# Reordered attention steps, and zero rows written during attention instead of before the experts

**Trace summary.** The page is one execution under the profiler, slowest core; times in us unless marked ns, Lnnn a source line. Parts: engine busy times, 40 slices in busy tenths (PEclk is TensorE's granted clock), DMA queues, the critical chain, the costliest instruction groups (busy, mean ns, idle before and its releaser), DMA issues. The chain is left out here.

```text
span 1626.9 us, 40347 instructions
## 1 busy us (share of the span) xinstructions
PE 1389.1 (85%) x12384; PEld 919.4 (57%) x12385; DVE 1090.3 (67%) x2886; ACT 721.7 (44%) x1429; POOL 524.8 (32%) x653
## 2 busy tenths in 40 slices
PE   1799989998999889998898719999999999957775
PEld 1244545454554445454455318888888888845554
DVE  4566787777777878778864246566674555548886
ACT  1355556554555556555552214343434444412332
POOL 4212233323423243332321124444440000046662
PEclk9678899989899999999997559999999999977887
DMA  2200010110011010110000053333321111133331
GB/s 79 87 12 27 21 40 21 39 32 26 19 39 39 20 38 19 39 39 19 20 14 14 14 163 111 97 93 106 109 85 45 45 45 45 34 96 95 116 114 58
DMA packets 64492, 88.41 MB, mean 54 GB/s; under 512 B 7587, under 2 KB 52019, under 8 KB 64438
## 3 DMA queue, kind: packets, MB, share of 16 engines
q1 hardware_dynamic: 42566, 44.95, 9.0%
q0 software_dynamic: 10176, 31.47, 6.5%
q10 hardware_dynamic: 11696, 11.27, 2.0%
HBM read 56.70 MB, written 30.97 MB: 54 GB/s over the span
## 5 line engine op out<-in xcount | busy, mean ns | idle before, releaser
L439 ACT ACTIVATE prob<-s 128x512 f32<-128x512 f32 (+1 forms) x512 | 273.0, 545 | 255.5 <-PE s L884 144.2
L578 DVE TENSOR_REDUCE negm_x<-s 128x2 f32<-128x512 f32 x256 | 170.9, 681 | 68.8 <-PE s L854 67.8
L1397 DVE CAST hid_h<-hf 128x256 bf16<-128x256 f32 x312 | 104.2, 336 | 155.9 <-ACT hf L1332 153.9
L578 DVE TENSOR_REDUCE negm_c<-s 128x2 f32<-128x256 f32 (+1 forms) x256 | 138.3, 550 | 86.0 <-PE s L856 84.1
L1454 PE MATMUL hb<-nx_h,w_h 128*128 128x256 bf16 x624 | 171.6, 275 | 8.3 <-ACT hf L1332 5.4
L1332 ACT ACTIVATE hf<-hb,b 128x256 f32<-128x256 f32 x312 | 135.3, 474 | 95.6 <-PE hb L1454 76.1
L1469 PE MATMUL yb<-w_h,hid_h 128*128 x624 | 170.0, 272 | 8.0 <-DVE hid_l L1400 7.3
L1454 PE MATMUL hb<-nx_l,w_h 128*128 128x256 bf16 x624 | 171.3, 274 | 0.0
L1454 PE MATMUL hb<-nx_h,w_l 128*128 128x256 bf16 x624 | 171.2, 274 | 0.0
L1469 PE MATMUL yb<-w_h,hid_l 128*128 x624 | 170.0, 272 | 0.0
L1469 PE MATMUL yb<-w_l,hid_h 128*128 x624 | 170.0, 272 | 0.0
(11 more groups left out here) (289 smaller groups left out, 2963.1 us busy)
## 6 DMA issues: line engine op xcount, KB each, us to landing
wf<-in_fc POOLq DMA_DIRECT2D x28, 512.0 KB, 4.3
xt<-xs SPq DMA_DIRECT2D x39, 256.0 KB, 2.7
ys<-yt ACTq DMA_DIRECT2D x39, 256.0 KB, 2.2
ctxb<-in_ctx SPq DMA_DIRECT2D x16, 512.0 KB, 3.7
res<-in_x SPq DMA_DIRECT2D x16, 256.0 KB
u_d<-uo SPq DMA_DIRECT2D x16, 256.0 KB, 2.3
u<-u_d SPq DMA_DIRECT2D x16, 256.0 KB, 2.8
out<-out_t SPq DMA_DIRECT2D x16, 256.0 KB, 2.5
```

The source lines that it names most:

```text
L439: act.activation(prob[:, n % NPT, :, lo:S], s2[n % 2][:, :, lo:S], ACT.Exp).then_inc(p_full, 1)
L578: v.tensor_reduce(negm[k][:, qq, h0:h0 + 3:2], s1[n % 2][:, :, 0:keys], AX.X, ALU.max, negate=True).then_inc(s1_free, 1)
L1397: v.tensor_copy(hid[0][:, f, :], hf[:, f % NH, :]).then_inc(s_hi, 1)
```

**Starting point.**

- runs, us: 1627.3, 1621.61, 1612.25 (median 1621.61)
- the profiled execution, us: 1628.61 (span of its profile 1626.9)
- busy share of the span: PE 85%, PEld 57%, DVE 67%, ACT 44%, POOL 32%
- matmul busy in 500 to 700 us: PE 181.38 of 200 us, DVE 155.03 us, granted clock 1.00
- DMA over the span: 88.41 MB, mean 54 GB/s

**Task.**

```python
# for each of 16 sequences, 16 heads of width 16
x   = x + softmax(split(layernorm(x)) @ split(ctx[..., :256]).T + b + mask) @ split(ctx[..., 256:])   # "x" attention
nx  = layernorm(x);  q, k, v = split(nx @ Wqkv + bqkv)
x   = x + softmax(causal(q @ k.T / 4)) @ v @ Wo + bo                                                  # "c" attention
nx2 = layernorm(x)
g   = softmax(top2(nx2 @ gate_W))                 # two of eight experts a token
x   = x + sum_e g[e] * (gelu(nx2 @ fc1[e].T + b1[e]) @ fc2[e].T + b2[e])
...                                               # closing block: patch scan, fp8 product
```

**Modification.** Steps of VectorE, ScalarE and TensorE within a turn are moved, and the zeros behind the regions are written by the sync queue during attention: before each sequence's rows can get there, its 256-row window of all eight regions is filled (17 windows of 8 x 256 KB). The experts' block no longer writes zeros.

```diff
 # sync queue, attention
+            regions = xs[0:E * REGION, :].rearrange("(e r) d -> e r d", e=E)
+            def clean(i, before):
+                wait(sp, s_clean, before)
+                for e in range(E):
+                    sp.dma_start(regions[e, bass.ds(i * S, S), :].rearrange("(s p) d -> p s d", p=P),
+                                 empty[:].unsqueeze(1).broadcast_to((P, QT, D))).then_inc(s_clean, 16)
+            clean(0, 0)
+            clean(1, 16 * E)
             with sp.Fori(2, B) as b:
                 load_ctx(Turn(b, 2), 0)
+                clean(b, b * (16 * E))
+            clean(B, B * (16 * E))
 # GpSimd, r_scatter
                 passed(pool, RD, "placeu", t, lag)
+                pool.wait_ge(s_clean, (t.b(lag) + 1) * (16 * E))
 # ScalarE, between the rows
                 if c2:
-                    o_evac("c", t, 2)
+                    o_evac("c", t, 2, [0])
                 if c1:
                     evac_pairs(kt["c"], t, "c_kt0", 1, 0)
                     evac_pairs(qt["c"], t, "c_qt0", 1, 0)
                 if x:
                     evac_pairs(qt["x"], t, "x_m1", 0, 1)
+                if c2:
+                    o_evac("c", t, 2, [1])
 ...
-                    if c2 and n == 6:
+                    if c2 and n == 5:
                         c_at(t, 2)
 # VectorE, first row
-                    if r and n == 0:
-                        r_ends(t, 3)
 ...
-                    if c1 and n == 7:
+                    if r and 7 <= n < 10:
+                        r_place(t, 3, n - 7)
+                    if c1 and n == 9:
                         c_center(t, 1, xin[:, parity(t.b(1))], 2)
-                    if r and 8 <= n < 11:
-                        r_place(t, 3, n - 8)
 # VectorE, between the rows and second row
                 if c1:
-                    c_v(t, 1)
                     evac_pairs(kt["c"], t, "c_kt1", 1, 1)
                     evac_pairs(qt["c"], t, "c_qt1", 1, 1)
 ...
                 for n in range(STEPS):
                     if c1:
                         maxes("c", t, 1, n)
+                    if c1 and n == 0:
+                        c_v(t, 1)
 ...
+                    if c2 and n == 4:
+                        r_ends(t, 2)
+                    if x_next and n == 6:
+                        x_low(t, -1, "k")
+                    if c2 and n == 7:
+                        c_xp(t, 2)
                     if c2 and n == 8:
-                        c_xp(t, 2)
-                    if c2 and n == 9:
                         c_stats2(t, 2)
-                    if c2 and n == 10:
+                    if c2 and n == 9:
                         c_aggr2(t, 2)
-                    if x_next and n == 11:
-                        x_low(t, -1, "k")
-                    if x_next and n == 12:
+                    if x_next and n == 10:
                         x_low(t, -1, "q")
-                    if c2 and n == 13:
+                    if c2 and n == 12:
                         c_xh2(t, 2)
 # TensorE, between the rows and second row
                 if c2:
                     pv_quad("c", t, 2, STEPS // 2 - 1)
-                if c1:
-                    c_v(t, 1, 1)
                 if x:
                     scores_read("x", t, 0)
                 if c1:
                     k_pairs("c", t, 1)
                     q_pairs("c", t, 1)
                 if x:
                     m_pairs("x", t, 0)
+                if c1:
+                    c_v(t, 1, 1)
 ...
-                    if c2 and n == 5:
+                    if c2 and n == 4:
                         turn_over(att["c"], t, "c_at", 2, ...)
-                    if c2 and n == 7:
+                    if c2 and n == 6:
                         c_wo(t, 2)
 # experts: the zeros go
-        def pad(eng, experts):
-            eng.wait_ge(s_zero, 1)
-            eng.wait_ge(s_tab, FILLED)
-            for e in experts:
-                r = eng.value_load(pad_u[0:1, e:e + 1], min_val=e * REGION, max_val=e * REGION + B * S)
-                eng.dma_start(rows_of(xs, r, SLOTS), zeros[:].unsqueeze(1).broadcast_to((P, ST, D))).then_inc(s_padded, 16)
 ...
-            pad(sp, range(0, E // 2))
-            sp.wait_ge(s_padded, 16 * E)
             sp.wait_ge(s_tab, TABLE)
 ...
             act.activation(eg[:], keep["gap"][:], ACT.Exp).then_inc(s_eg, 1)
-            pad(act, range(E // 2, E))
```

More of the change, by code:

```diff
@@ L168, in attention_phase @@
         s_load, s_ctx, s_set = sem("a_load"), sem("a_ctx"), sem("a_pool_setup")
-        s_empty, s_x = sem("a_empty_rows"), sem("a_x")
+        s_empty, s_x, s_clean = sem("a_empty_rows"), sem("a_x"), sem("a_clean_rows")
         t_full, t_free = [sem(f"t_full{n}") for n in range(NBANK)], [sem(f"t_free{n}") for n in range(NBANK)]
@@ L285, in _ @@
             sp.wait_ge(s_empty, 16 * spare)
+            sp.wait_ge(s_clean, (B + 1) * (16 * E))
             sp.wait_ge(s_u, 16 * B)
@@ L376, in r_scatter @@
                 passed(pool, RD, "placeu", t, lag)
+                pool.wait_ge(s_clean, (t.b(lag) + 1) * (16 * E))
+                pool.sem_inc(s_seen[pool.engine], 1)
                 for k in range(TOPK):
@@ L439, in exps, with o_evac @@
                 act.activation(prob[:, n % NPT, :, lo:S], s2[n % 2][:, :, lo:S], ACT.Exp).then_inc(p_full, 1)
[L441 to L444, removed]
+            def o_evac(k, t, lag, parts=(0, 1)):
+                if 0 in parts:
+                    products_done(act, k, t, lag)
+                    t_wait_full(act, t, f"{k}_back1", lag, 1)
+                for n in parts:
                     last = act.activation(ot[k][:, 2 * n:2 * n + 2, :], ob[:, 2 * n:2 * n + 2, :], ACT.Copy)
-                last.then_inc(o_free, 1)
+                if 1 in parts:
+                    last.then_inc(o_free, 1)
             def c_high(t, lag, tt):
@@ L689, in r_ends @@
             def r_ends(t, lag):
+                t_wait_full(v, t, "r_cnt", lag, 1)
                 for tt in range(QT):
@@ L766, in turn @@
                         x_q(t, -1)
+                    if c2 and n == 4:
[4 more added lines that the diff above has]
+                        c_xp(t, 2)
                     if c2 and n == 8:
-                        c_xp(t, 2)
+                        c_stats2(t, 2)
                     if c2 and n == 9:
-                        c_stats2(t, 2)
-                    if c2 and n == 10:
                         c_aggr2(t, 2)
-                    if x_next and n == 11:
-                        x_low(t, -1, "k")
-                    if x_next and n == 12:
+                    if x_next and n == 10:
                         x_low(t, -1, "q")
-                    if c2 and n == 13:
+                    if c2 and n == 12:
                         c_xh2(t, 2)
@@ L1184, in expert_phase @@
     PARTS = (KD * F + FT * D) // CHUNK
-    FILLED, TABLE = 1, 17
+    TABLE = 16
     PEEL, LAST = 3, 2
@@ L1198, in expert_phase @@
         ex, ex7, row = sb("ex", [1, NTILE]), sb("ex7", [1, NTILE], U32), sb("row", [1, NTILE])
-        row_u, pad_u = sb("row_u", [1, NTILE], U32), sb("pad_u", [1, E], U32)
-        zeros = sb("zeros", [P, D])
+        row_u = sb("row_u", [1, NTILE], U32)
         s_plug, s_plug_out = sem("plug_steps"), sem("plug_stored")
@@ L1213, in expert_phase @@
         yb = [ctx.enter_context(nc.psum_tensor(f"yb{n}", [P, 512], F32)) for n in range(ST)]
-        s_b1, s_w, s_split, s_zero, s_padded = sem("b1_load"), sem("w_load"), sem("w_split"), sem("zeros_set"), sem("rows_padded")
+        s_b1, s_w, s_split = sem("b1_load"), sem("w_load"), sem("w_split")
         s_first, s_high0 = [sem(f"w_first{n}") for n in range(PARTS)], sem("w_first_high")
@@ L1288, in _ @@
         def _(pool):
-            pool.memset(zeros[:], 0.0).then_inc(s_zero, 1)
             def split_weights(e):
@@ L1352, in after @@
                 v.wait_ge(s_tab, count[0])
-            after(v.tensor_copy(pad_u[:], base[0:1, :]))
             after(v.memset(one8[:], 1.0))
```

**Forecast.** The prediction took TensorE to set the time in the attention turns. Its terms, 1621.6 - 19 - 8 - 8, summed to about 1587 us; it predicted 1588 us, between 1566 and 1607.

**After the run.** The kernel now needs 2.5% less time.

The changed kernel takes 1583.37 us (median of four runs, 1573.42 to 1584.98) against 1618.53 us before (median of four runs): 35.2 us less, a ratio of 0.975 (95% interval 0.971 to 0.979). Its profiled execution took 1584.15 us, with a span of 1582.5 us.

A forecast was written before the change was run, and what follows sets the result against it.

The forecast's parts named there:

- The stand of the query and key product for its bank: In attention's turns, the first such product waits 1.27 us until VectorE adds the counts; counting one step earlier wins 19 us.
- End rows, earlier low parts and a shorter stretch between the rows: In attention, end rows moving to the second row and these other moves win 0.5 us a turn, 8 us in all.
- The moved value copy gives back some of it: In attention, the value copy (0.69 us) now follows the first maximum and returns an unsized part of the 8 us.
- The zeros, 8 of 10 us at the experts' start: The first tile loads at 962.7 us, its table ready at 952.7; without zeros about 8 of 10 us are won.
- Writes of 34 MB in attention cost nothing: Zeros spread over attention meet DMA engines about a tenth busy, and no load there has little slack.
- The danger named, VectorE as the limit of the second row: In attention, 2.3 us more there lengthen each of 16 turns, giving 1650 us; chance of a slower kernel 0.04.
- TensorE's idle rest: In attention, TensorE is busy 181 of 200 us; the idle time, about 4 us a turn, can be won.
- The 2.3 us that VectorE's second row was to get: Work put into that row in attention, 2.3 us, lengthening every turn if VectorE limits the row.

**Why the prediction was right in the sum and wrong in its terms.**

The main cause of the 35.2 us is a shorter attention turn: at full clock it fell from 51.4 to 49.0 us, and the largest single part is the counting of tokens one step earlier. With the counts alone moved the kernel took 1609.8 us instead of 1619.7; with the counts alone put back it took 1596.3 instead of 1583.4. In the traces the stretch from the first gate (ScalarE's first copy of the gate's logits) to the start of the experts takes 745.4 us instead of 772.1 and 775.6 (two traces of the kernel before), and from there to the last expert product 474.0 instead of 479.7 and 480.0; what follows takes 200 to 201 us in all three. So attention gives 27 to 30 us and the experts' start about 6. The forecast of 1588 us (1566 to 1607) held, but its terms erred both ways, and that they nearly cancelled is luck.

- **The stand of the query and key product for its bank, 16 turns by 1.2 us, 19 us.** The mechanism was right: the 1.27 us stand vanishes with the counts moved and comes back with them put back, end rows or not. The size was too large: the step is worth 9.9 us alone and 12.9 us within the change. This is the term that failed. It multiplied a stand of full-clock turns by all turns, but the 13.3 us in ten turns from which it was taken are those of the whole execution: the counts are added sixteen times, and in that trace only ten of them make TensorE stand. Where a low TensorE clock comes ahead of the product there is no stand to win; low-clock turns got about 0.3 us shorter (53.05 to 52.8 us, and 52.2 to 51.9).
- **End rows, earlier low parts and a shorter stretch between the rows, 0.5 us a turn, 8 us in all.** Too small for what won, and blind to what lost. The shorter stretch is worth 1.0 us a turn at full clock (6.6 us of the kernel when put back), the end rows (two comparisons of VectorE a turn) 0.5 us (2.6 us of the kernel, within the scatter). The causal output path, which the diff moves a step earlier too, was not counted. It costs 0.75 us a turn: TensorE stands 0.51 us for VectorE and 0.66 us for ScalarE. With that path put back the kernel took 1573.9 us, and a turn 48.25 us instead of 49.0; the intervals of the two totals overlap, so it is the turn that shows the loss.
- **The moved value copy gives back some of it.** Not seen: with the stretch between the rows as before, the copy's old place included, the full microsecond was lost; the copy was not moved by itself.
- **The zeros, 8 of 10 us at the experts' start.** At the first product it is 7.7 us, as forecast: 15.2 us after the block begins, against 22.9 with the zeros there. The first tile is loaded 9 us earlier, and then VectorE holds it, as forecast too: its product is done at 918.1 us, and VectorE takes it up at 919.96, after a weight split and four small steps. In the whole kernel putting the zeros back cost 1.9 us, within the scatter. Up to the last product of the experts the block takes 472.3 to 474.0 us in five traces without the zeros at its start and 476.7 to 480.9 in four with them, so 6.1 us are kept on average.
- **Writes of 34 MB in attention cost nothing.** Right, as far as the turns show: at full clock one takes 49.0 us with or without them.
- **The danger named, VectorE as the limit of the second row, 1650 us.** It did not come. VectorE had room for the end rows, which even got shorter; what TensorE came to stand for was the dependent chain that had been pulled forward.
- **Off the list: the clock.** The sum took the same clock before and after. Between 200 and 840 us the granted clock was 0.98 and 0.97 in two traces of before, 0.96 after and 0.93 with the output path put back. A low-clock turn is 1.7 us longer than a full-clock one before and 2.9 us after, so part of the shortening goes back in each of them. The trace after has four turns so lengthened, those of before four and five, and that with the counts alone moved six (the last two turns, where attention runs empty, left out).
- **Slips in the working.** TensorE's idle rest was put at 4 us a turn; 18.6 us of 200 are 4.8 us in a turn of 51.4. The 2.3 us that VectorE's second row was to get are 2.43 by its own rows, 1.74 and 0.69.

The parts do not add up to the whole in kernel time. At full clock the parts of attention, put back one at a time, make 2.1 of the 2.4 us a turn. In the kernel's time they make only 12.6 us (12.9 + 6.6 + 2.6 - 9.5), and in their traces 19.0 us of the 27 to 30 from the first gate to the start of the experts. The earlier low part of the keys was not tried by itself, and the turns with a low clock differ from run to run; to which part the rest belongs stays open.

**What to carry to other kernels.**

A stand read from one turn should be priced by the turns in which it occurs, and a list of waits over the whole execution has their number: ten here, not sixteen. Look also at the turns with another clock, where the waiting engine comes later by itself. A step on a dependent chain is not won by moving it earlier; look whether its input is there, or the engine that issues it in order stands for it, as TensorE did for the turned heads. When a start-up delay is taken away, time the stage behind it too, and in more than one trace: here one pair showed that stage 5 us slower, and seven other traces did not.

**What the runs showed of the hardware.**

**VectorE's end rows cost two to four times less where GpSimd is quiet.** The end rows are two comparisons of 128x256 a turn. Same operation, same tiles; before, their place overlapped GpSimd's residual sum and value copy, after it did not. Durations are least/median/greatest ns. The end rows before:

```profile
L691 DVE TENSOR_SCALAR eqb<-cf,bounds x32: 343/696/1355, 174.5 to 931.4; 128x256 bf16<-128x256 f32 x32
```

After:

```profile
L712 DVE TENSOR_SCALAR eqb<-cf,bounds x32: 341/344/350, 141.2 to 877.8; 128x256 bf16<-128x256 f32 x32
```

With the end rows alone put back:

```profile
L712 DVE TENSOR_SCALAR eqb<-cf,bounds x32: 344/694/1355, 163.0 to 895.5; 128x256 bf16<-128x256 f32 x32
```

The centring of the residual input did the same, from a median of 555 ns (greatest 1211) to 400 (409), once it left the side of GpSimd's product with the patch gain; with only the counts and this centring moved it was 406 (410). The Trainium skill (SBUF — State Buffer, "Who interferes with whom") says that VectorE's two-port modes, and its instructions with two inputs in SBUF, share a port pair with GpSimd under an exclusive lock, held for a whole instruction by whichever issues first. The trace agrees in outline: in one turn of the kernel before, the first end row starts at 489.48 us beside GpSimd's sum and takes 1.12 us, so it ends 0.15 us after the sum.

```profile
489.19 1.26 POOL L340 TENSOR_TENSOR res<-res,att_x 128x512 f32 x1 [7.66 <-DVE att_x L603]
...
L691 DVE TENSOR_SCALAR eqb<-cf,bounds x1: 1123/1123/1123, 489.5 to 489.5; 128x256 bf16<-128x256 f32 x1
```

Held back until the sum was done, it would have ended a whole undisturbed pass, 0.34 us, after it. Times on GpSimd are rough in the trace, and whether the end rows ran in a two-port mode no run here shows.

In the experts' block VectorE's low part of the tile's rows, which has two inputs, took 691 ns at its quickest and up to 2484 beside GpSimd's weight splits. TensorE waited for it at the first tile only, where it took 0.69 us. What the long ones cost the block was not tried by itself.

**The granted clock fell while TensorE was busy.** In the changed kernel, from the end of one turn into the next (start:end, us, busy us of PE, PEld, DVE, ACT and POOL, PEclk, DMA share, GB/s):

```profile
648.00:659.80 11.80, 10.64 (x132) 7.29 (x132) 9.92 (x22) 7.43 (x12) 3.05 (x4) 1.00 0.00 0
659.80:670.00 10.20, 10.20 (x82) 4.28 (x78) 8.11 (x30) 5.41 (x14) 4.88 (x8) 0.51 0.02 6
```

For 10.2 us it is at about half, the lower of its two levels, 1.2 instead of 2.4 GHz, after TensorE had been busy for 10.64 of 11.8 us. That turn took 51.9 us instead of 49.0. The Trainium skill (TensorE: Matmul & The Clock Gate, "Part 1") has the lower level as that of an idle engine, which activity releases; the busy time in these rows does not look idle, though ends of matmuls are modelled in the trace, and the measurement decides. What brings these spells on was not found.
